# An eight-core transformer-block kernel: its front end rebuilt (loads, weight sums, q/k/v preparation, key fill)

## The chip, the cores and the metric

The kernel runs on all 8 cores of one Trainium2 chip, one batch element per core, with no traffic between cores. The metric is the device time in microseconds (us) of the slowest core. The kernel before takes 233.69 us (median of 3 runs, 232.2 to 233.87). Engines are called PE (TensorE, matrix products), PEld (its weight loads), DVE (VectorE), ACT (ScalarE), POOL (GpSimd) and SP (SyncE, which issues the loads).

## The reference

Each core computes, for its 512 tokens of 256 features, four blocks in turn, all steered by a condition vector of 64 numbers:

```python
# L0: gated MLP with quantised activations and a ternary down weight
h  = x * ((cond @ norm_w.T + 1) * rsqrt(mean(x*x) + 1e-6))
val, gate = split(h @ up_w.T)                 # 1024 + 1024 features
h  = val * gelu(gate)
y  = act_quant(h) @ weight_quant(down_w).T + x   # weight_quant needs mean(|down_w|) over the whole weight
# L1: adapter whose two 256x128 weights are generated from cond (16 MB of generator weights)
Wd_b = Wd + 0.1 * (cond @ Wdd.T + bdd);  Wu_b = Wu + 0.1 * (cond @ Wdu.T + bdu)
x  = y + relu(y @ Wd_b.T + bd) @ Wu_b.T + bu
# L2: attention (16 heads of 16) and SwiGLU, each behind gamma(cond) * rmsnorm(x) + beta(cond)
# L3: layer norm, plus tanh(cond @ lin_w.T + lin_b)
```

## The kernel before, in words

Features lie on the 128 partitions (KD = 2 groups), tokens along the free axis (KT = 4 tiles of 128). Nothing is scheduled by a planner: each engine has its own program, written out in order, and semaphores join them. An fp32 product is made from three fp32r passes over high and low parts, so each operand is first split: ACT writes the high part, DVE (or POOL) subtracts it from the raw value to get the low part.

The front end runs as follows. SP issues all loads on one queue: the condition (`cond`), the norm weight, x transposed (`xres`), the up weight in four pieces (`up_raw`), x by tokens (`xtok`), the down weight, then the 16 generator chunks of 1 MB (`chunk`, six buffers, so chunk 6 waits until chunk 0 is used). PE turns the condition into per-feature scales (`cond_products`), DVE scales x into `xs_f`, ACT and DVE split it and the up weight. Then a loop over the four token tiles n: PE makes the gate product (12 passes into `gate_ps`), the value product (12 passes into `val_ps`), transposes the quantised tile (`qT_ps`), and makes the down product of an earlier tile; ACT applies gelu; DVE multiplies, finds the row maximum and quantises. PE takes two chunks per turn of the loop (`generate`, L1007). The down weight's mean needs a sum over the weight: DVE reduces it (`wabs`, L698), one small product adds over partitions (L1080), and then DVE quantises the weight (L707 to L711).

After the loop the last tiles finish, the first generated weight is transposed, and the adapter's down product runs (`y_ps` L970). PE then takes the last chunks, with `keep_busy` products (L986) whose results nobody reads between the last ones. The second generated weight, the adapter's up product, the norm, and the q, k and v products follow, then attention.

POOL meanwhile fills constants: a memset of `kpad` (the padded keys, L404), then `sel`, `minus`, small copies, and `qring`. High parts of the x rows are written by a DVE copy (`high_x1`, L739).

## Time and profile before

| | |
|---|---|
| median of 3 runs | 233.69 us |
| span of the profiled execution, slowest core (core 0) | 230.2 us |
| between that span and the median | 3.5 us |
| spans of the eight cores | 222.1 to 230.2 us |
| PE busy | 196.2 us, 85% |
| DVE busy | 146.2 us, 64% |
| ACT busy | 107.4 us, 47% |
| POOL busy | 45.0 us, 20% |
| moved by DMA | 31.84 MB |

The table is the top of the profile's page. Busy time says how full an engine was, not whether it was waited for; for that one reads the chain of waits, which goes back from the last instruction to whatever released it. The span is counted from the first to the last instruction of the core; the device time also has what lies around it. The page gives no separate device time for the profiled execution, so it is taken as its span plus that 3.5 us.

### The profile page before, as it was taken

The page shows a single profiled execution, that of the slowest core. Times are in us where ns is not written, and L with a number is a line of the kernel's source. Part 1 is how long each engine was busy: PE and PEld are TensorE (multiplying, and loading weights), DVE is VectorE, ACT ScalarE, POOL GpSimd, SP SyncE. Part 2 cuts the span into 40 slices and gives each one's busy share as a digit, 9 for nine tenths or more (in the row PEclk, how much of TensorE's full clock was granted, in tenths as well). Part 3 has the DMA queues.
Part 4 walks back from the last instruction along what each step waited for, and adds up shares of the span by engine and source line. Part 5 has one row for each costly group of instructions (what it writes and reads, how often), then busy time and mean ns, then how long its engine had stood idle before and what let it go on. Part 6 is the DMA issues. An engine that isn't in the chain of part 4 may idle for free.

```text
span 230.2 us, 3094 instructions; the slowest of 8 cores (222.1 to 230.2 us)
## 1 busy us (share of the span) xinstructions
PE 196.2 (85%) x1152; PEld 130.8 (57%) x1152; DVE 146.2 (64%) x293; ACT 107.4 (47%) x167; POOL 45.0 (20%) x57
## 2 busy tenths in 40 slices
PE   0479469999976598899899999999999899999981
PEld 0476256676532323478556544434257799999950
DVE  0055389834677482666999866868047878888652
ACT  2067901303053001434289845776795565454362
POOL 6000000000119930002123490029900000000000
PEclk9999958999999799999999999999999999999997
DMA  5999999999599925946594000000000000000002
GB/s 126 214 307 250 328 314 314 325 346 280 201 278 288 423 95 165 383 185 137 195 201 62 1 1 4 2 0 1 4 0 0 3 0 0 4 0 4 0 0 91
DMA packets 11959, 31.84 MB, mean 138 GB/s; under 512 B 1140, under 2 KB 6172, under 8 KB 9896
## 3 DMA queue, kind: packets, MB, share of 16 engines
q1 hardware_dynamic: 10952, 30.26, 42.8%
q10 hardware_dynamic: 992, 1.38, 2.3%
q8 instruction: 9, 0.15, 0.3%
q14 instruction: 6, 0.05, 0.1%
HBM read 28.97 MB, written 2.62 MB: 137 GB/s over the span
## 4 chain that ended last, share of the span: by engine, by line
PE 58%; DVE 20%; DMA 8%; ACT 7%; SPq 4%; issue 1%; DVEq 0%; ACTq 0%
PE pair L970 19%; DVE mx L873 9%; DMA down_raw<-in_down_wT 8%; PE pair L1183 7%; PE gate_ps L970 5%; PE pair L1168 4%; SPq L319 4%; PE val_ps L970 4%; PE pair L1173 4%; PE gen_down_ps L1007 3%; PE gen_up_ps L1007 2%; DVE rows_hi L739 2%; PE y_ps L1057 2%; DVE xres L666 1%; ACT pbuf L456 1%
## 5 line engine op out<-in xcount | busy, mean ns | idle before, releaser
L873 DVE TENSOR_REDUCE mx<-pair 128x1 f32<-128x512 f32 x64 | 42.4, 688 | 10.6 <-PE pair L1168 10.3
L456 ACT ACTIVATE pbuf<-pair 128x1024 f32<-128x1024 f32 x32 | 32.3, 1025 | 18.7 <-PE pair L1178 9.5
L1168 PE MATMUL pair<-kpad,qring 128*128 128x512 f32 x64 | 28.5, 453 | 1.9 <-DVE mx L873 0.8
L1173 PE MATMUL pair<-qring,kpad 128*128 128x512 f32 x64 | 23.0, 411 | 0.7 <-ACT pbuf L456 0.7
L1168 PEld LDWEIGHTS pair<-kpad,qring 128*128 128x128 f32 x64 | 11.8, 187 | 19.5 <-DVE mx L873 16.1
L1183 PE MATMUL pair<-pbuf,vaug 128*32 128x512 f32 (+1 forms) x160 | 16.4, 515 | 0.0
L1173 PEld LDWEIGHTS pair<-qring,kpad 128*128 128x128 f32 x64 | 11.5, 188 | 6.4 <-ACT pbuf L456 2.8
L384 POOL TENSOR_TENSOR rows_lo<-xres,rows_hi 128x256 fp32r<-128x256 f32 x3 | 2.4, 805 | 62.8 <-DVE rows_hi L739 62.8
L442 POOL TENSOR_TENSOR diag<-neg_ident,mx 128x512 fp32r<-128x512 f32 x6 | 6.6, 1102 | 40.9 <-DVE mx L873 32.1
L456 ACT ACTIVATE qT<-qT_ps 128x1024 bf16<-128x1024 bf16 x4 | 4.1, 1024 | 20.3 <-PE qT_ps L1047 20.3
L456 ACT ACTIVATE p_hi<-pf 128x256 fp32r<-128x256 f32 x16 | 6.7, 418 | 12.2 <-DVE pf L666 12.2
L456 ACT ACTIVATE silu<-g,fb 128x256 f32<-128x256 f32 x16 | 8.1, 507 | 5.0 <-DVE g L940 5.0
L970 PE MATMUL gate_ps<-up_hi,xs_lo 128*128 128x512 f32 x16 | 8.8, 551 | 1.6 <-DVE up_lo L680 1.2
L456 ACT ACTIVATE gelu<-gate_ps,r 128x1024 f32<-128x1024 f32 x4 | 4.5, 1114 | 11.9 <-PE gate_ps L970 11.8
L970 PE MATMUL pair<-p_hi,fout_lo 128*128 128x256 f32 x32 | 9.3, 292 | 0.7 <-DVE p_lo L927 0.6
L970 PE MATMUL pair<-rows_hi,fgate_lo 128*128 128x258 f32 (+1 forms) x32 | 9.5, 298 | 0.0
L970 PE MATMUL pair<-rows_hi,fhid_lo 128*128 128x258 f32 (+1 forms) x32 | 9.1, 283 | 0.0
L970 PE MATMUL pair<-rows_hi,fhid_hi 128*128 128x258 f32 (+1 forms) x32 | 9.1, 283 | 0.0
L970 PE MATMUL pair<-rows_lo,fgate_hi 128*128 128x258 f32 (+1 forms) x32 | 9.0, 282 | 0.0
L970 PE MATMUL pair<-p_lo,fout_hi 128*128 128x256 f32 x32 | 9.0, 282 | 0.0
L970 PE MATMUL pair<-rows_hi,fgate_hi 128*128 128x258 f32 (+1 forms) x32 | 9.0, 282 | 0.0
L970 PE MATMUL pair<-p_hi,fout_hi 128*128 128x256 f32 x32 | 9.0, 282 | 0.0
(238 smaller groups left out, 489.2 us busy)
## 6 DMA issues: line engine op xcount, KB each, us to landing
chunk<-in_gen_w SPq DMA_DIRECT2D x16, 1024.0 KB, 14.9
up_raw<-in_up_wT SPq DMA_DIRECT2D x4, 512.0 KB, 11.5
down_raw<-in_down_wT SPq DMA_DIRECT2D x1, 1024.0 KB, 18.3
fgate_raw<-in_gate_wT SPq DMA_DIRECT2D x1, 1024.0 KB, 5.3
fhid_raw<-in_hid_wT SPq DMA_DIRECT2D x1, 1024.0 KB, 7.5
fout_raw<-in_out_wT SPq DMA_DIRECT2D x1, 1024.0 KB, 10.3
k_parts<-k_stage SPq DMA_DIRECT2D x2, 512.0 KB, 3.7
qring<-q_parts SPq DMA_DIRECT2D x3, 256.0 KB, 4.3
```

Source lines behind the costliest of these rows:

```text
L319: sp.dma_start(dst, src).then_inc(S[name], 16)
L384: return g.tensor_tensor(out, a, b, ALU.subtract)
L442: g.tensor_tensor(diag[hd % 2][:], neg_ident[:].unsqueeze(1).broadcast_to([P, KT, P]), mx[:, KT * hd:KT * (hd + 1)].unsqueeze(2).broadcast ...
L456: return nc.scalar.activation(out, in_, fn, **kw)
L739: v.tensor_copy(h_hi[:, :, cols], xres[:, :, cols]).then_inc(S["x1_hi"], 1)
L873: v.tensor_reduce(mx[:, n:n + 1], mx_ps[:, qt % 2], AX, ALU.max).then_inc(S["mx"], 1)
L970: ins = mm(out, s(k), m(k), start=first and n == 0, stop=last and n == len(steps) - 1)
L1007: ins = mm(gen_ps[part][32 * c:32 * (c + 1)], cond[:, i], chunk[j % NBUF][:, c], start=i == 0, stop=i == ROUNDS - 1)
L1057: ins = mm(y_ps[:, 0:D], qT[:, k], dq[:, k], start=k == 0, stop=k == KF - 1)
L1168: mm(mx_ps[:, qt % 2], qring[:, hd // 2, qt * P:(qt + 1) * P], kpad[:, hd, :], start=True, stop=True) \
L1173: return mm(st_ps[kt // 2][:, kt % 2], kpad[:, hd, kt * P:(kt + 1) * P], qring[:, hd // 2, :], start=True, stop=hd >= EARLY)
L1183: ins = mm(out[AUG * c:AUG * (c + 1)], vaug[:, kt, GH * G + c, :], pbuf[:, (GH * G + c) % NSLOT, kt, cs], start=kt == 0, stop=kt == KT - 1)
```

## The change

- **Loads.** The host lays x, the up, down, q, k, v, output and feed-forward weights out by partition, so each load takes one contiguous row of 4 to 8 KB per partition instead of several rows of 1 to 4 KB. The order on SP's queue changes: up pieces 0 and 1 come before x by tokens; bias, base and the small vectors come behind chunk 3, the other seven condition weights (issued by ACT at the start before) behind chunk 5, and q/k/v, now one load, behind chunk 15.
- **Condition.** Only a column of 128 numbers is loaded; DVE spreads it into `cond`. PE multiplies the norm weight at the start, and the other seven in turn n = 3 of the loop instead of at the start.
- **Warm-up products.** PE runs 12 products of zeros ahead of the condition products and 12 behind them, into a bank that is overwritten.
- **Splits.** ACT writes the high part of the scaled x straight from `xres` (scale in the activation), per feature group; DVE gets the low part in one instruction per group. `xs_f` is gone.
- **Tables.** ACT's function tables are preloaded: sqrt at the start, gelu behind the root; tanh moves behind the loop.
- **Down weight's sum.** DVE's reduction moves from ahead of the loop to behind the first tile's multiply; PE's small product moves behind the gate product of n = 1.
- **q/k/v preparation.** High parts go from DVE to ACT, the low part of k to POOL, those of q and v stay on DVE but move; the beta products leave the loop (q, k: behind the second generated weight's transposes; v: between the q/k products). The q/k products start on feature group 0 as soon as that group is ready.
- **Key fill.** The one memset of `kpad` becomes six.
- **Keep-busy.** Three of the last chunks that had no `keep_busy` products behind them get four each; the four behind the second transposes go.

PE's program from its start to the first products (`cond_ps`-type products write `y_ps` and `gen_down_ps`). Before:

```order
L980 MATMUL y_ps<-cond,condw 128x1 [waits cond_loaded,norm_loaded]
L980 MATMUL y_ps<-cond,condw 128x1
L980 MATMUL gen_down_ps<-cond,condw 128x1 [waits condw_loaded]
L980 MATMUL gen_down_ps<-cond,condw 128x1 x13
L970 MATMUL gate_ps<-up_hi,xs_lo 128x512 [waits up_lo,xs_lo,consts]
```

Now:

```order
L1020 MATMUL gate_ps<-warm 128x512 [waits warm]
L1020 MATMUL gate_ps<-warm 128x512 x11
L1009 MATMUL y_ps<-cond_col,condw 128x1 [waits col_loaded,norm_loaded]
L1009 MATMUL y_ps<-cond_col,condw 128x1
L1020 MATMUL gate_ps<-warm 128x512 x12
L999 MATMUL gate_ps<-up_hi,xs_lo 128x512 [waits up_lo,xs_lo]
```

The fourteen products that waited for the seven condition weights are gone from here, and 24 products of zeros stand around the two that are left.

DVE's program around the first tile's multiply (`h`), before:

```order
L695 RECIPROCAL r<-rms 128x4 [waits rms]
L698 TENSOR_REDUCE wabs<-down_raw 128x1 [waits down_loaded]
L700 TENSOR_SCALAR wmean<-y_ps 128x1 [waits wsum]
L702 RECIPROCAL wrec<-wmean 128x1 [waits wq_chain]
L703 TENSOR_SCALAR wdq<-wmean 128x1
L666 SCALAR_TENSOR_TENSOR h<-val_ps,r,gelu 128x1024 [waits gelu,val_done]
L760 TENSOR_REDUCE amax<-h 128x1 [waits h]
```

Now:

```order
L701 RECIPROCAL r<-rms 128x4 [waits rms]
L703 TENSOR_TENSOR up_lo<-up_raw,up_hi 128x1024 [waits up_hi] x2
L679 SCALAR_TENSOR_TENSOR h<-val_ps,r,gelu 128x1024 [waits gelu,val_done]
L709 TENSOR_REDUCE wabs<-down_raw 128x1 [waits down_loaded]
L783 TENSOR_REDUCE amax<-h 128x1 [waits h]
L785 TENSOR_SCALAR amax<-amax 128x1 [waits qchain]
L787 RECIPROCAL arc<-amax 128x1 [waits qchain]
L714 TENSOR_SCALAR wmean<-y_ps 128x1 [waits wsum]
```

The reduction, and with it the wait for the down weight's load, now stands behind `h`.

POOL's program from the last row part to the constants of attention, before:

```order
L384 TENSOR_TENSOR rows_lo<-xres,rows_hi 128x2x128 [waits x1_hi] x3
L404 MEMSET kpad 128x6144 [waits val_done]
L407 MEMSET sel 128x1536 [waits x1]
L408 MEMSET minus 8x512
L414 CAST sel<-ident 128x32 [waits fills]
```

Now:

```order
L386 TENSOR_TENSOR rows_lo<-xres,rows_hi 128x2x128 [waits x1_hi] x3
L407 MEMSET kpad 128x1024 [waits val_done]
L407 MEMSET kpad 128x1024 x5
L410 MEMSET sel 128x1536 [waits x1]
L411 MEMSET minus 8x512
L417 CAST sel<-ident 128x32 [waits fills]
```

The fill of 6144 columns is six fills of 1024, one right behind the other; nothing else on POOL moved here.

The diff, cut to its core:

```diff
+KFILL = (NH - 2 * SPREAD_PAIRS) // 2
...
+WARM = (12, 12)
...
-            load(cond[:], dram["cond"], "cond_loaded")
+            load(cond_col[:], dram["cond_col"], "col_loaded")
             load(condw[:, 0], dram["cond_w"][0], "norm_loaded")
-            load(xres[:], dram["xT"].rearrange("(k p) t -> p k t", p=P), "xT_loaded")
-            for n in range(4):
-                load(up_raw[:, :, up_cols(n)], dram["up_wT"][:, up_cols(n)].rearrange("(k p) n -> p k n", p=P),
-                     f"up{n}_loaded")
-                if n == 0:
-                    load(xtok[:], dram["x"].rearrange("(t p) d -> p t d", p=P), "x_loaded")
-            load(down_raw[:].rearrange("p (k n) -> p k n", k=KF), dram["down_wT"].rearrange("(k p) n -> p k n", p=P),
-                 "down_loaded")
+            load(xres[:], dram["xT"], "xT_loaded")
+            load(up_raw[:, 0], dram["up_wT"][0], "up0_loaded")
+            load(up_raw[:, 1], dram["up_wT"][1], "up1_loaded")
+            load(xtok[:], dram["x"], "x_loaded")
+            load(up_raw[:, 2], dram["up_wT"][2], "up2_loaded")
+            load(up_raw[:, 3], dram["up_wT"][3], "up3_loaded")
+            load(down_raw[:], dram["down_wT"], "down_loaded")
             for j in range(NCHUNK):
                 load_chunk(j)
-                if j == 1:
-                    for n in "qkv":
-                        load(raw_w[n][:], dram[f"w{n}T"].rearrange("(k p) n -> p k n", p=P), "qkv_loaded")
+                if j == 3:
                     load(base[:], dram["gen_base"], "base_loaded")
-                    load(bias[:], dram["gen_bias"], "bias_loaded")
-            load(raw_w["o"][:], dram["woT"].rearrange("g p n -> p g n"), "wo_loaded")
+                    load(bias[:], dram["gen_bias"], "base_loaded")
+                    load(vecs[:], dram["vec"], "vecs_loaded")
+                if j == 5:
+                    load(condw[:, 1:8], dram["cond_w"][1:8].rearrange("m c d -> c m d"), "condw_loaded")
+            load(qkv_raw[:], dram["qkv_w"], "qkv_loaded")
+            load(raw_w["o"][:], dram["woT"], "wo_loaded")
...
-            g.memset(kpad[:, 2 * SPREAD_PAIRS:].bitcast(F32), 0.0).then_inc(S["fills"], 1)
+            for hd in range(2 * SPREAD_PAIRS, NH, 2):
+                g.memset(kpad[:, hd:hd + 2].bitcast(F32), 0.0).then_inc(S["fills"], 1)
...
+            pool.wait_ge(S["fills"], KFILL + 3)
+            pool.wait_ge(S["q"], KT)
+            pool.wait_ge(S["w_hi"], 2)
+            sub(w_lo["k"][:], raw_w["k"][:], w_hi["k"][:].bitcast(F32)).then_inc(S["wk_lo"], 1)
...
+            nc.scalar.preload_act_table_set("sqrt_and_others")
+            act.wait_ge(S["cv_norm"], 1)
+            act.wait_ge(S["xT_loaded"], 16)
+            for k in range(KD):
+                f(xs_hi[:, k], xres[:, k], ACT.Copy, scale=cv[:, C_NORM, k:k + 1]).then_inc(S["xs_hi"], 1)
...
+            high_up(0, 0, 1)
+            high_up(0, 1, 2)
+            high_up(1, 0, 2)
...
+            nc.scalar.preload_act_table_set("gelu_and_others")
+            high_up(2, 0, 2)
+            high_up(3, 0, 2)
...
+            act.wait_ge(S["qkv_loaded"], 16)
+            for n in "qkv":
+                f(w_hi[n][:], raw_w[n][:], ACT.Copy).then_inc(S["w_hi"], 1)
...
+            for i, (n, k0, k1) in enumerate(((0, 0, 1), (0, 1, 2), (1, 0, 2), (2, 0, 2), (3, 0, 2))):
+                if i == 3:
+                    dve.wait_ge(S["rms"], 1)
+                    v.reciprocal(r0[:], rms[:]).then_inc(S["r0"], 1)
+                dve.wait_ge(S["up_hi"], i + 1)
+                v.tensor_tensor(up_lo[:, n, k0:k1], up_raw[:, n, k0:k1], up_hi[:, n, k0:k1].bitcast(F32), ALU.subtract) \
+                    .then_inc(S["up_lo"], 1)
...
                 stt(h[:], val_ps[:], pv(r0, n), gelu[:], ALU.mult, ALU.mult).then_inc(S["h"], 1)
+                if n == 0:
+                    down_scale()
...
+                if n == 0:
+                    down_factors()
+                    dve.wait_ge(S["wq_chain"], 3)
...
-                if n == 2:
+                if n == 3:
+                    beta_constants()
                     later_constants()
-                if n == 3:
-                    beta_shares()
...
-            parts_of_weights()
             generated(1)
             low_generated(1)
+            low_weight(0, "q")
+            beta_shares()
...
+            def warm_up(count):
+
+                for _ in range(count):
+                    mm(gate_ps[:, 0:L], warm[:], warm[:].unsqueeze(1).broadcast_to([P, KT, P]), start=True, stop=True)
+
+            pe.wait_ge(S["warm"], 1)
+            warm_up(WARM[0])
             pe.wait_ge(S["norm_loaded"], 16)
-            pe.wait_ge(S["cond_loaded"], 16)
+            pe.wait_ge(S["col_loaded"], 16)
             cond_products(norm_ps, 0, 1)
-            pe.wait_ge(S["condw_loaded"], 16)
-            cond_products(cond_ps, 1, 8)
+            warm_up(WARM[1])
...
+            def value_beta():
+                pe.wait_ge(S["beta"], KD)
                 for k in range(KD):
                     ins = mm(bv_ps, beta_b[:, k], raw_w["v"][:, k], start=k == 0, stop=k == KD - 1)
                 ins.then_inc(S["bqk_ps"], 1)
...
-                up(gate_ps, FF, n, 1).then_inc(S["gate_done"], 1)
+                up(gate_ps, n, 0).then_inc(S["gate_done"], 1)
+                if n == 1:
+                    pe.wait_ge(S["consts"], 11)
+                    pe.wait_ge(S["down_abs"], 1)
+                    mm(y_ps[:, D:D + 1], ones[:], wabs[:], start=True, stop=True).then_inc(S["wsum"], 1)
...
+                up(val_ps, n, 2).then_inc(S["val_done"], 1)
+                if n == 3:
+                    pe.wait_ge(S["condw_loaded"], 16)
+                    cond_products(cond_ps, 1, 8)
...
-            generate(NCHUNK - 3 - taken[0])
+            while taken[0] < NCHUNK - 3:
+                generate(1)
+                keep_busy(4, spare)
             for count in (4, 4, 2):
                 generate(1)
                 keep_busy(count, spare)
             turn_generated(1)
-            keep_busy(4, spare)
+            beta_products()
...
-            pe.wait_ge(S["w_lo"], 3)
-            pe.wait_ge(S["h_lo"], KD)
+            pe.wait_ge(S["w_lo"], 1)
+            pe.wait_ge(S["bqk"], 1)
             for i, (n, m) in enumerate(QK):
-                product(qk_ps[n, m], (cut(w_hi[n], m * P, P), cut(w_lo[n], m * P, P)), moving, range(KD)) \
-                    .then_inc(S["qk_ps"], 1)
+                for k in range(KD):
+                    if i == 0:
+                        pe.wait_ge(S["h_lo"], k + 1)
+                    if i == 1 and k == 0:
+                        pe.wait_ge(S["wk_lo"], 1)
+                    ins = product(qk_ps[n, m], (cut(w_hi[n], m * P, P), cut(w_lo[n], m * P, P)), moving, (k,),
+                                  k == 0, k == KD - 1)
+                ins.then_inc(S["qk_ps"], 1)
                 if i == 1:
-
+                    value_beta()
...
+        "up_wT": rows(t(a["L0_cond_up_w"])).reshape(P, KD, 4, L)[:, :, [2, 3, 0, 1]].transpose(2, 0, 1, 3),
+        "down_wT": rows(t(a["L0_cond_down_w"])).reshape(P, KF * D), "gen_w": gen_w,
+        "gen_base": both(a["L1_cond_Wd"], a["L1_cond_Wu"]), "gen_bias": both(a["L1_cond_bdd"], a["L1_cond_bdu"]),
```

## Rows read from the trace of the kernel before

**Rows 1.** Spans and granted TensorE clock of the cores.

```profile
core 0: 230.2 us, clock 0.971
core 1: 223.0 us, clock 0.981
```

**Rows 2.** Chain of waits of core 0: start us, duration us, what.

```profile
9.99 18.27 DMA down_raw<-in_down_wT
28.29 2.30 DVE wabs L698
31.46 5.16 PE gate_ps L970 x12
...
42.12 2.82 PE gate_ps L970 x12
...
49.77 1.68 PE gen_up_ps L1027 x16
51.45 0.97 PE gen_up_ps L1030 x4
...
71.38 5.07 DVE rows_hi L739
...
83.96 0.97 PE pair L986 x4
```

**Rows 3.** Timeline of the first 28 us: start, duration, engine, line, op; idle and releaser.

```profile
0.74 0.20 POOL L386 MEMSET ones<- 128x128 f32 x1 [0.29 <-POOLq L1410]
...
8.81 1.01 PE L980 MATMUL y_ps<-cond,condw 64*128 64x1 f32 x4 [8.81 <-DMA condw<-in_cond_w]
13.40 1.06 ACT L456 ACTIVATE xs_hi<-xs_f 128x1024 fp32r<-128x1024 f32 x1 [9.96 <-DVE xs_f L674]
15.64 0.42 ACT L456 ACTIVATE sqtok<-xtok 128x256 f32<-128x256 f32 x1 [0.24 <-DMA xtok<-in_x]
...
17.68 2.21 ACT L456 ACTIVATE up_hi<-up_raw 128x1024 fp32r<-128x1024 f32 x2
22.49 1.28 ACT L456 ACT_TABLE_LOAD   x1
22.50 1.23 DVE L680 TENSOR_TENSOR up_lo<-up_raw,up_hi 128x1024 fp32r<-128x1024 f32 x1 [1.36 <-ACT up_hi L456]
23.78 0.30 ACT L456 ACTIVATE rms<-ssq,eps 128x4 f32<-128x4 f32 x1
```

**Rows 4.** Stretches of core 0: PE, PEld, DVE, ACT, POOL busy; granted clock, DMA share, GB/s.

```profile
4.00:12.00 8.00, 3.19 (x15) 3.19 (x16) 0.16 (x1) 0.00 (x0) 0.58 (x1) 1.00 0.95 208
12.00:24.00 12.00, 10.66 (x36) 8.73 (x37) 7.22 (x10) 8.60 (x15) 0.00 (x0) 1.00 0.95 284
32.00:48.00 16.00, 16.00 (x81) 10.25 (x80) 12.61 (x20) 3.25 (x3) 0.00 (x0) 0.87 0.98 320
31.50:35.80 4.30, 4.30 (x10) 3.43 (x11) 4.13 (x10) 0.00 (x0) 0.00 (x0) 0.50 1.04 331
72.80:77.30 4.50, 0.00 (x0) 0.00 (x0) 4.40 (x3) 0.15 (x1) 4.50 (x5) 0.98 0.95 391
77.40:80.20 2.80, 2.80 (x6) 1.77 (x6) 0.00 (x0) 0.00 (x0) 2.74 (x18) 0.50 1.00 422
```

**Rows 5.** The same columns for core 1.

```profile
4.00:12.00 8.00, 5.71 (x27) 5.71 (x27) 2.84 (x5) 2.86 (x6) 0.58 (x1) 1.00 1.03 315
```

**Rows 6.** Timeline of POOL and DVE around the key fill.

```profile
68.76 0.29 DVE L739 CAST rows_hi<-xres 128x256 fp32r<-128x256 f32 x1 [1.31 <-ACT xres L456]
69.75 5.22 POOL L404 MEMSET kpad<- 128x6144 f32 x1
74.91 1.38 POOL L407 MEMSET sel<- 128x1536 f32 x1
```

**Rows 7.** Timeline of DVE: small constants, and low parts ahead of the q/k products.

```profile
59.08 0.65 DVE L721 TENSOR_TENSOR w<-vecs 128x2 f32<-128x2 f32 x1
93.96 1.41 DVE L666 SCALAR_TENSOR_TENSOR rows_lo<-xres,cv,rows_hi 128x512 fp32r<-128x512 f32 x2
```

More of the change, by code:

```diff
@@ L211, in build @@
         beta_b = at("beta_b", [P, KD, P])
+        warm = at("warm", [P, P], BF16, over="beta_b")
         dn_f = at("dn_f", [P, L])
@@ L666, in stt @@
                 return v.scalar_tensor_tensor(out=out, in0=in0, scalar=scalar, in1=in1, op0=op0, op1=op1)
+            v.memset(warm[:], 0.0).then_inc(S["warm"], 1)
+            flat = cond[:].rearrange("p i m -> p (i m)")
+            v.memset(flat, 0.0).then_inc(S["warm"], 1)
+            dve.wait_ge(S["warm"], 2)
+            dve.wait_ge(S["col_loaded"], 16)
+            for s in range(2):
+                rows = slice(C * s, C * (s + 1))
+                v.tensor_copy(flat[rows, s:s + 34 * (ROUNDS - 1) + 1:34],
+                              cond_col[rows].broadcast_to([C, ROUNDS])).then_inc(S["cond_set"], 1)
             dve.wait_ge(S["cond_ps"], 1)
@@ L1225, in _ @@
             maxima_upto(2)
+            pe.wait_ge(S["w_lo"], 2)
             values(0)
```

192 lines of the change are left out of this document (85 added, 107 removed).

## The prediction

> **What bounds the kernel now.** I looked at the cores first. Core 0 spans 230.2 us, core 1 only 223.0 [rows 1], so the slowest core loses something that the others do not, and the metric follows that core. The chain of waits of core 0 says where: it begins with the load of the down weight, issued at 9.99 and landed 18.27 us later, goes on through DVE's sum over it (2.30, from 28.29) and PE's small product, and only at 31.46 does the second gate product start [rows 2]. From there to the norm behind the adapter it is nearly all PE, one product after another. Two things stand out in that stretch. The gate product at 31.46 takes 5.16 us, the one at 42.12 only 2.82 for the same 12 passes: the granted clock was 0.50 in the first, the 1.2 GHz level [rows 2, 4]. And at 71.38 a DVE copy of 256 columns takes 5.07 us [rows 2]. Beside it [rows 6] POOL's memset of the keys runs from 69.75 to 74.97 and the next one to 76.29; the copy ends at 76.44. It sat out both. PE waits meanwhile, and its next six passes again run at clock 0.50 (2.80 us) [rows 4]. No chunk load stands in this chain.
>
> The sum is made against the profiled execution: span 230.2 plus 3.5 us around it, which is 233.7 and equals the median of the runs.
>
> **Start to the second gate product (31.46 before).** The chain is rebuilt by hand. The warm memset releases PE at about 1.2 (estimate: POOL's first constant starts at 0.74 and takes 0.2 [rows 3], and DVE's has nothing to wait for either). Twelve 512-column products at the 1.2 GHz level take 12 x 0.43 = 5.2 (5.16 for 12) [rows 2], to 6.4; the norm products 1.0 [rows 3] and DVE's scale 0.2 give 7.6. ACT then works without a break: high x 1.06, two up pieces 2.2 (with two more starts, 0.3), to 11.2; four squares with their reads 2.1 (15.64 to the pieces at 17.68), root 0.30, gelu table 1.28, to 15.0; third up piece 1.1, DVE's low part 1.23 [rows 3]: the value product starts at about 17.5, its second half is ready at 18.6. The first gate product runs at about 10.4 to 13.8, hidden under ACT. So PE idles some 3.6 us. Before, the stretch of 4.5 us without a product was followed by clock 0.50 [rows 4], and the product at 31.46, behind the wait for the down weight, ran at 0.50 too. Between products back to back it stayed up. 3.6 is nearer to 4.5, so I price the value product at 5.2 instead of 2.8; the other end is 2.4 less. It ends at 22.7, and the second gate product starts there: **gain 8.8**, and being behind a full product, it runs in 2.8 instead of 5.16: **gain 2.4**.
>
> Do the loads come in time? Needed are: x by tokens (2.16 MB into the queue) at 11.2, up piece 3 (2.7 MB) at 15.0, piece 4 (3.2 MB) at 16.1, the down weight (4.3 MB) at 24. From 3 us on at 320 GB/s [rows 4] they land at 9.8, 11.4, 13.0 and 16.4. Hidden, all of them. If that cover goes, x by tokens is late first.
>
> **The down weight's sum.** Behind the first multiply DVE starts it at 24.1 and ends at 26.4; PE ends the gate product at 25.5, waits 0.9 and makes the small product, 0.6 (between the sum's end at 30.59 and the gate product lie 0.87 with its releases [rows 2]): **cost 1.5**. DVE's quantisation then ends near 34, 3 us behind the second value product, and the tile's multiply with it; PE has the chunk, the transposes and the third gate product (1.0 + 0.6 + 2.8) to do before it asks for that tile. Hidden; without that cover 3.
>
> **Loop.** The q/k/v beta products leave turn 2: 1.68 + 0.97 = **gain 2.65** [rows 2]. The seven condition weights enter turn 3: 28 one-column passes at 1.68/16 = 0.105 [rows 2]: **cost 2.9**. Their load stands behind chunk 5, lands near 40, is asked for near 50. DVE's constants now wait for tanh, which waits for ACT's last evacuations, and what is queued behind them is the residual of the last tile, which PE waits for. The five small instructions take about 1.2 (0.65 for the first two [rows 7]), some of it beside PE's down product: **cost 0.75**, ends 0 and 1.5.
>
> **Key fill.** Six parts of 5.22/6 = 0.87 [rows 6]. The copy must wait at least for the part that runs, at most for all six and `sel`. The nearest row is the one wait there is: it sat out the running memset and the next, and then got in although a third stood behind them. By that pattern it waits for the rest of one part and one more, 1.3 on average; 5.07 less 0.29 for the copy itself (the one at 68.76 [rows 6]) less 1.3: **gain 3.5**, ends 0 and 4.7. PE's pause before the adapter's product shrinks to about 1.5, so its six passes take 1.4 instead of 2.80 [rows 4]: **gain 1.4**. The Trainium skill (SBUF — State Buffer, section on the two sides and their ports) says that GpSimd and VectorE share one port pair under a lock held for a whole instruction, by whichever starts first. By that alone the copy would wait for one part, 0.4 on average, and the time would be 0.9 less; the row, with two memsets sat out, says otherwise.
>
> **Last chunks.** Twelve more keep-busy products, three times 0.97 [rows 2]: **cost 2.9**, unless PE would wait for chunks there anyway. The beta products for q and k (1.68) replace four keep-busy (0.97) under the wait for the second generated weight's low part.
>
> **q/k products.** The value's beta product enters between them (0.97 [rows 2]); DVE's low part of q and a small copy stand ahead of the residual (0.1 left over); starting on group 0 saves one of two low parts, 1.41/2 = 0.7 [rows 7]: **cost 0.4**. High parts on ACT and k's low part on POOL run beside work that is longer. Attention and what follows is untouched.
>
> Sum: 8.8 + 2.4 - 1.5 + 2.65 - 2.9 - 0.75 + 3.5 + 1.4 - 2.9 - 0.4 = 10.3. 233.7 - 10.3 = **223.4 us**. Core 1, which started its second gate product some 8 us sooner, gains only what stands behind that point and ends within 1 us of core 0; so the gain is one of the slow cores, and the cores come together.
>
> **Rivals.**
> *Fill as one block.* Back to back, the six memsets let the copy in only behind `sel`. For: between the keys' memset and `sel` nothing got in. Against: something did ahead of the copies behind `minus`. Then the 3.5 and the 1.4 are lost: 228.3. Chance 0.2.
> *Clock holds, or the fill lets go at once.* The 3.6 us pause costs nothing (-2.4), the copy waits for one part (-0.9): 220.1. For: the 4.5 us without a product had still read clock 0.98 itself [rows 4], so the level had only just fallen. Chance 0.22.
> *The loads come no faster.* Core 0 moved only 208 GB/s from 4 to 12 us, but core 1 had 315 with the same short rows [rows 4, 5]: the two together may share a limit, whatever the layout. At 208 the x by tokens lands at 13.4, 2.2 late, and all behind it: 225.6. Chance 0.15. The Trainium skill (DMA: Bandwidth & Descriptors, Specifications) asks only 512 bytes a transfer for line rate; by it the old rows of 1 and 2 KB were long enough, which is this case. Core 1 agrees, core 0 does not.
> *Chunks become the bound.* 22.0 MB must land before the last chunk's product, which the sum puts at 76. At 320 GB/s that is at 72; at 284, core 0's rate from 12 to 24 [rows 4], it is at 80.5: 4.5 later, 228. The buffers do not hold it back, since each chunk's slot is free before the stream reaches it. Chance 0.1.
> *Slower.* PE's clock stays at the lower level through the loop, since DVE is now later than PE and pauses are more: six products from the second gate on at 5.2 instead of 2.8 cost 2.4 each. It decides from the fifth (10.3/2.4); six make 223.4 + 14.4 = 237.8. Against: before, the clock rose within the product at 31.46 and stayed. Chance 0.03.
> *Forecast as summed.* Chance 0.3.
>
> **Numbers.** Predicted 223.4. The range takes in the two single-fault cases at 228 and the fast one, with the fill and clock ends: 218.5 to 229. A measurement of this kernel can tell about 1% from no change, 2.3 us. Only the slow case, and three faults at once, reach that line (two, as 228.3 + 2.2, stay under 231.4): faster 0.95, same 0.02, slower 0.03.
>
> **What would show it.** The second gate product of the slowest core at 20 to 23 us and in 2.8; the value product before it at 5.2 (clock) or 2.8; the L766 copy of the last tile at 0.9 to 2.0 us, 5 if the fill is one block; the adapter's six passes in 1.5; PE not waiting for a DMA at the last chunks; core spans within 3 us of each other. The prediction is wrong if PE waits for loads before 15 us, if the chunks end the chain, or if the copy still takes 5.

## The result: no faster, where 10 us were forecast

Over 20 runs of each the changed kernel took 233.49 us (232.22 to 235.15) and the kernel before 232.97 (228.89 to 234.34). The ratio of the comparison is 1.0114, 95% interval 1.0076 to 1.0152; the two medians alone give 1.002. So the change bought nothing and cost something between nothing and 1.5%. Some executions of any kernel are longer at a lower granted clock, and the ratios in this document leave such slow runs out, most of them of the kernel before, so that a ratio can lie up to 1.5% above what the medians give. Forecast were 223.4, and a chance of 0.95 for faster; that is wrong.

The spans and granted clocks of the cores in the profiled execution after the change (compare [rows 1]):

```profile
core 0: 230.5 us, clock 0.941
core 1: 229.5 us, clock 0.959
core 2: 221.6 us, clock 0.973
core 3: 228.3 us, clock 0.958
core 4: 223.0 us, clock 0.960
core 5: 230.6 us, clock 0.958
core 6: 229.6 us, clock 0.959
core 7: 228.7 us, clock 0.959
```

Six cores lie close together at 228 to 231, and two are some 8 us shorter. Before, they were spread over 222 to 230. Core 5 is the slowest, so the chain is read there. Its rows answer to [rows 2] (start us, duration us, what):

```profile
3.39 9.84 DMA xtok<-in_x
...
19.40 4.63 PE val_ps L999 x12
...
33.57 2.82 PE gate_ps L999 x12
...
42.99 2.75 PE gate_ps L999 x12
...
50.57 3.21 PE gen_up_ps L1009 x28
53.79 1.24 PE gen_down_ps L1042 x8
...
57.48 1.87 PE y_ps L1097 x8
59.34 1.87 PE gen_down_ps L1042 x8
...
65.83 6.26 DVE rows_hi L766
...
73.02 2.90 PE y_ps L999 x6
75.92 1.87 PE gen_up_ps L1042 x8
77.79 1.24 PE pair L1015 x4
```

The second gate product starts where the first value product ends, at 19.40 + 4.63 = 24.03, and not at 31.46 any more. The gate product of n = 2 starts 8.55 us sooner, that of n = 3 11.2 sooner (42.99 against 54.19). Then all of it is handed back, in three places that these rows show. The condition products are followed by products that take nearly twice their time: 1.87 for a down product that takes 0.89 in the turn before. The copy of `x1_hi` takes 6.26 us, 1.2 *more* than before. And the last chunks have more keep-busy products behind them, the first of them at a low clock. The last chunk ends at 87.9 in both kernels.

The stretches of core 5 in which the clock matters (PE, PEld, DVE, ACT, POOL busy; granted clock, DMA share, GB/s; compare [rows 4]):

```profile
19.40:24.10 4.70, 4.70 (x14) 3.69 (x15) 1.12 (x2) 0.64 (x1) 0.00 (x0) 0.64 1.02 340
50.40:53.70 3.30, 3.30 (x29) 3.20 (x28) 2.98 (x6) 0.00 (x0) 0.00 (x0) 1.00 1.03 343
53.80:61.80 8.00, 6.95 (x44) 3.03 (x44) 3.68 (x10) 1.30 (x2) 0.68 (x1) 0.57 0.66 237
73.00:76.00 3.00, 2.98 (x10) 1.98 (x14) 0.00 (x0) 0.04 (x1) 2.94 (x18) 0.50 0.97 270
```

During the condition products the clock still reads 1.00; over the 8 us behind them it reads 0.57. In the kernel before it read 1.00 in all eight cores from 50 to 64 us; here it is below 1.00 somewhere in that stretch in all eight.

The copy and GpSimd beside it, in core 5 (timeline; compare [rows 6]):

```profile
65.19 5.42 POOL L407 MEMSET kpad<- 128x1024 f32 x6
65.83 6.25 DVE L766 CAST rows_hi<-xres 128x256 fp32r<-128x256 f32 x1 [0.55 <-ACT xres L462]
70.55 1.38 POOL L410 MEMSET sel<- 128x1536 f32 x1
```

and in core 2:

```profile
63.56 5.56 POOL L407 MEMSET kpad<- 128x1024 f32 x6
64.19 1.35 DVE L766 CAST rows_hi<-xres 128x256 fp32r<-128x256 f32 x1 [0.55 <-ACT xres L462]
```

In both cores the copy begins 0.63 us behind the start of the first fill. In core 5 it ends at 72.08, which is 0.15 behind the end of `sel` (70.55 + 1.38): it waited through all six fills and `sel`. In core 2 it got in between two fills. Core 4 got in one fill sooner (0.45 us), the other six took 6.23 to 6.25. Cores 2 and 4 are the two short ones.

### The profile page after: what moved, and what is told of

The parts are those of the page before. It is cut to its first block, busy times and chain, and to the rows that moved or that the text cites. A ratio compares the mean times of both kernels' runs of the same rounds, so it can differ in the third digit from the quotient of the medians.

```text
span 230.6 us, 3166 instructions; the slowest of 8 cores (221.6 to 230.6 us)
## 1 busy us (share of the span) xinstructions
PE 203.6 (88%) x1184; PEld 129.6 (56%) x1184; DVE 147.2 (64%) x293; ACT 106.7 (46%) x170; POOL 46.2 (20%) x63
## 4 chain that ended last, share of the span: by engine, by line
PE 62%; DVE 20%; ACT 8%; DMA 4%; issue 2%; SPq 1%; DVEq 0%; ACTq 0%
PE pair L999 19%; DVE mx L902 9%; PE pair L1233 7%; PE val_ps L999 6%; DMA xtok<-in_x 4%; PE pair L1218 4%; PE pair L1223 4%; PE gen_down_ps L1042 4%; PE gen_up_ps L1042 3%; DVE rows_hi L766 3%; PE pair L1015 3%; PE gate_ps L999 2%; PE y_ps L1097 2%; PE gen_up_ps L1009 1%; ACT pbuf L462 1%
## 5 line engine op out<-in xcount | busy, mean ns | idle before, releaser
L462 ACT ACTIVATE pbuf<-pair 128x1024 f32<-128x1024 f32 x32 | 32.4, 1026 | 18.6 <-PE pair L1228 9.4
L462 ACT ACTIVATE qT<-qT_ps 128x1024 bf16<-128x1024 bf16 x4 | 4.1, 1024 | 24.6 <-PE qT_ps L1087 24.6
L999 PE MATMUL val_ps<-up_hi,xs_lo 128*128 128x512 f32 x16 | 7.4, 460 | 4.2 <-DVE up_lo L703 4.2
L1015 PE MATMUL pair<-ident_b 128*128 128x512 bf16 x41 | 10.7, 389 | 0.0
L679 DVE SCALAR_TENSOR_TENSOR h<-val_ps,r,gelu 128x1024 f32<-128x1024 f32 x4 | 5.1, 1282 | 8.3 <-PE val_ps L999 8.3
L1042 PE MATMUL gen_down_ps<-chunk,cond 128*32 128x512 f32 x64 | 9.6, 676 | 0.0
L1042 PE MATMUL gen_up_ps<-chunk,cond 128*32 128x512 f32 x64 | 9.2, 660 | 0.0
## 6 DMA issues: line engine op xcount, KB each, us to landing
chunk<-in_gen_w SPq DMA_DIRECT2D x16, 1024.0 KB, 15.4
```

Of the source, the lines that this page charges most:

```text
L462: return nc.scalar.activation(out, in_, fn, **kw)
L679: return v.scalar_tensor_tensor(out=out, in0=in0, scalar=scalar, in1=in1, op0=op0, op1=op1)
L999: ins = mm(out, s(k), m(k), start=first and n == 0, stop=last and n == len(steps) - 1)
L1015: mm(bank, ident_b[:], ident_b[:].unsqueeze(1).broadcast_to([P, KT, P]), start=True, stop=True)
L1042: ins = mm(gen_ps[part][32 * c:32 * (c + 1)], cond[:, i], chunk[j % NBUF][:, c], start=i == 0, stop=i == ROUNDS - 1)
```

## The experiments

Twelve kernels ran, in three groups of four on one chip each (e1 to e4, e5 to e8, e9 to e12); the kernel before ran beside each group at 231.99, 231.24 and 232.55. Each entry gives the time (median), the ratio to the kernel before in the same group, and what the profiled cores show. Times within a group compare directly. Ratios of different groups compare only roughly, since the kernel before behind them differs by over 1%: in the third group alone, e9's 233.32 with 1.018 puts it at 229.2, e12's 222.96 with 0.9587 at 232.6. "Loop's end" is the end of the last down product, "last chunk" the end of the last chunk's product, both the middle of the eight cores. They stand at 64.4 and 82.5 in the kernel before, at 62.8 and 86.4 in the changed one.

**e1: the fills wait for the last copy.**

```diff
+            pool.wait_ge(S["x1_hi"], KT)
             for hd in range(2 * SPREAD_PAIRS, NH, 2):
                 g.memset(kpad[:, hd:hd + 2].bitcast(F32), 0.0).then_inc(S["fills"], 1)
```

> The changed kernel, with one wait added on GpSimd: the six key fills start only when the last x1_hi copy has been made, so nothing of GpSimd can run beside the copy of qT. Theory A (the copy that should have come between two fills waited through all six of them, the select and the subtraction in six of the eight cores, 6.2 us, and through one or two in the other two cores, 0.45 and 1.35 us): every core now behaves as those two, the copy at about 0.3 us, the adapter's passes at 1.6 us and not 2.9, the spans of all cores at 222 to 225 and the time about 8 us under the changed kernel's 233.5, near 225. Theory B (the path is closed elsewhere and the two short cores are short for another reason): the copy shrinks, the last chunks or the keys' preparation take the time back, and the time stays within 2 us of 233.5. Theory C: the fills now run beside the adapter's passes and the low parts of VectorE, and take 3 to 5 us there, so the time is 229 to 232.

Measured: 225.69 us, ratio 0.9747 (0.9618 to 0.9876). The copy takes 0.29 in all eight cores, the adapter's passes 1.66, the spans are 219.1 to 222.0, the last chunk ends at 77.7. Theory A. From the rows: copy 6.25 - 0.29 = 6.0, passes 2.90 - 1.66 = 1.2, first chunk and keep-busy 1.1, together 8.3, and the ratio fell by 0.0367, which is 8.5 us. (The quoted text names the copy's operand wrongly as qT; it is the last x1_hi copy. The rows above show that the wait ends with `sel`, not with the memset of `minus` behind it, which the text calls the subtraction.)

**e3: the same wait in the kernel before.**

> The kernel before, with the same wait added: its single key fill starts after the last x1_hi copy. Theory A (the copy of qT, 5.07 us, is waiting for the fill's end and is worth 0.29 by itself, and the clock for the passes behind it is then at its upper level): 4.8 us and 1.4 us off, about 227. Theory B: the fill then lands on the low parts behind the adapter and costs there what it cost before, so within 1 us of 233. If both this kernel and the changed one with the wait are faster than their parents by about the same, the six-part fill was worth nothing and the rest of the change must be judged between those two kernels: by the changed kernel's checkpoints it should then be a few us ahead at the second gate product and level at the end of the last chunk.

Measured: 228.45, ratio 0.9779 (0.9639 to 0.9919). Theory A in its mechanism: copy 0.29 in all cores, and the loop's end at 62.4, beside 62.2 in e1. So with the collision out of both, the cores stand level there in the middle; the change's lead of 4.6 us at the end of the last value product (49.6 against 54.2) is spent on the condition products and what runs behind them. The slowest cores differ by more: 57.7 against 51.6 at that product. By the ratio it gained 5.1 us of the 6 expected, by the medians 3.5: PE now waits for chunks in all eight cores, 1.5 to 3.6 us in each. With the wait in both kernels, what the rest of the change is worth is not settled: 0.3% by the ratios, far inside their intervals, 2.8 us by the medians.

**e4: the six fills in the kernel before, and nothing else.**

> The kernel before with nothing changed but the key fill, which is in six parts. Theory A (between parts VectorE gets in only by luck, and the slowest core is nearly always one that waited through all six, the select and the subtraction, 1.2 us more than through the single fill): 0 to 1.5 us slower, 233 to 234.5, with some single cores 4 to 6 us shorter than the rest. Theory B (the parts do let the copy in, and what was lost in the changed kernel was lost by the other edits): the copy falls to 1.4 us in all cores and the time to about 229.5.

Measured: 227.07, ratio 0.9784 (0.9678 to 0.989): 5 us faster, which neither theory said. The copy took 0.36 us in five cores and 5.26 in three:

```profile
62.17 5.56 POOL L406 MEMSET kpad<- 128x1024 f32 x6
63.80 0.36 DVE L741 CAST rows_hi<-xres 128x256 fp32r<-128x256 f32 x1 [0.51 <-ACT xres L458]
```

```profile
62.99 5.42 POOL L406 MEMSET kpad<- 128x1024 f32 x6
64.62 5.26 DVE L741 CAST rows_hi<-xres 128x256 fp32r<-128x256 f32 x1 [0.51 <-ACT xres L458]
```

(Core 5 and core 2; both copies begin 1.63 us behind the first fill.) Theory A's lottery is there, but I had its price wrong. The metric follows the slowest core, and in this kernel the cores reach the copy from 62.5 to 68.8 us. A core that loses 5 us there need not be the slowest if it came early, and here the two last cores were among the five that got in: the slowest is core 4 (225.9), which came in the middle, at 65.5, and lost; core 1, which came at 68.7 and got in, has 225.5. In the changed kernel the cores come to the copy within 3 us of each other, so it is enough that one of eight loses, and in the profiled execution six did.

**e9: one fill in the changed kernel.**

```diff
-            for hd in range(2 * SPREAD_PAIRS, NH, 2):
-                g.memset(kpad[:, hd:hd + 2].bitcast(F32), 0.0).then_inc(S["fills"], 1)
+            g.memset(kpad[:, 2 * SPREAD_PAIRS:].bitcast(F32), 0.0).then_inc(S["fills"], KFILL)
```

> The changed kernel with the key fill put back into one memset. In the kernel before the copy began 1.6 us behind the fill's start, in the changed one it begins 0.6 us behind it. Theory A (fill, select and copy form one block, and the six parts only open a rare chance): the copy takes 5.07 + 1.0 = 6.1 us in all eight cores, no core is spared, and the time is that of the changed kernel, 233.5, within 1 us. Theory B (the six parts themselves made the block longer): the copy takes about 5.1 us and the time is 1.2 us less. Theory C (the six parts are what cost the changed kernel its gain): 3 us less or more.

Measured: 233.32, ratio 1.018 (1.0121 to 1.0238). Theory A in its time, and nearly in its copy. The copy takes 6.05 us in six cores and 6.50 in two, and no core is short (227.7 to 230.8). In the two it waited through `minus` as well and ended 0.15 behind that. By the medians of the group the time is 1.003 of the kernel before's. Core 0:

```profile
62.54 5.22 POOL L406 MEMSET kpad<- 128x6144 f32 x1
63.18 6.05 DVE L765 CAST rows_hi<-xres 128x256 fp32r<-128x256 f32 x1 [0.55 <-ACT xres L461]
67.70 1.38 POOL L409 MEMSET sel<- 128x1536 f32 x1
```

The copy ends at 69.23, again 0.15 behind the end of `sel`, as it did before the change (76.44 against 76.29 [rows 6]). So 1.0 of the 1.2 us that the copy grew by is that it begins 0.64 behind the fill and not 1.63, and 0.2 is that six fills take longer than one.

**e7: a gap between the fills.**

```diff
             for hd in range(2 * SPREAD_PAIRS, NH, 2):
+                pool.wait_ge(S["fills"], (hd - 2 * SPREAD_PAIRS) // 2)
                 g.memset(kpad[:, hd:hd + 2].bitcast(F32), 0.0).then_inc(S["fills"], 1)
```

> The changed kernel with a wait of GpSimd on the end of each key fill before it starts the next one; the wait ahead of all six is left out. Theory A (VectorE gets in between two instructions of GpSimd only where the second is not already waiting to start, and the semaphore's round trip gives it that moment): the copy takes 0.3 to 1.4 us in all eight cores, never 6.2, and the time is about 8 us under the changed kernel, near 226. Theory B (which of the two engines gets in is settled by phase or by chance, gap or none): still some cores with 5 to 6 us, and the time near 233.

Measured: 225.05, ratio 0.9812 (0.9768 to 0.9856). Theory A. The copy takes 0.46 or 0.47 in all eight cores, and begins where it always did:

```profile
64.97 6.19 POOL L408 MEMSET kpad<- 128x1024 f32 x6
65.61 0.46 DVE L767 CAST rows_hi<-xres 128x256 fp32r<-128x256 f32 x1 [0.55 <-ACT xres L463]
```

The six fills take 6.19 and not 5.42: 0.15 of gap behind each of five. That gap is the whole edit, and where six cores of eight lost before, none does.

**e2: without the three extra groups of keep-busy products.**

```diff
-            while taken[0] < NCHUNK - 3:
-                generate(1)
-                keep_busy(4, spare)
+            generate(NCHUNK - 3 - taken[0])
```

> The changed kernel without the three groups of four keep-busy products behind the early ones of the last chunks. Theory A (they are plain work on TensorE's path, 12 products of about 0.23 us, and the first group longer at the 1.2 GHz level): 2.9 to 3.5 us come off, near 230.3. Theory B (they hold the clock up): without them the granted clock in the stretch from 79 to 88 us falls below what it is now, the chunks between take longer, and the time is within 1 us of 233.5 or above it. Theory C: the q product behind them waits for VectorE's and ScalarE's chain of the adapter in any case, and nothing changes though TensorE shows an idle gap of about 3 us.

Measured: 230.15, ratio 0.9924 (0.9882 to 0.9966), 0.019 or 4.4 us under the changed kernel's; by the medians it is 3.3. In core 5, which waited 6.70 us at its copy, the stretch from the start of the adapter's product to the end of the last chunk is 11.2 us long, in core 5 of the changed kernel 14.9. Theory A, but only while PE is late. In the four cores whose copy had got in (1.34 us), PE was earlier and waited 1.8 to 2.7 us for a load in the same place.

**e5: the condition products spread over the turn** (added to e1).

```diff
             up(gate_ps, n, 0).then_inc(S["gate_done"], 1)
+            cond_piece(n, 1)
...
             up(val_ps, n, 2).then_inc(S["val_done"], 1)
-            if n == 3:
-                pe.wait_ge(S["condw_loaded"], 16)
-                cond_products(cond_ps, 1, 8)
+            cond_piece(n, 4)
```

> The changed kernel with the wait ahead of the fills, and its 28 one-column condition products cut into seven groups of four that stand between the other products of the last turn, not in one block of 3.2 us. Theory A (the block is what the clock falls behind: in the changed kernel all eight cores show a granted clock below 1.0 somewhere from 50 to 64 us, in the kernel with the fills' wait alone six of eight, in the kernel before none): the clock stays at 1.00 from 50 to 64 us in all cores, the stretch from the end of the last value product to the end of the last down product, which is 12.6 us in the middle of the cores with the fills' wait alone, shrinks by the 3.2 that now stand before it and by the clock's 1 to 2.4 more, and the time is 1 to 2 us under that kernel's 225.7. Theory B (the clock fell for the pauses of PE in that stretch, where it waits for ACT's evacuations, or for nothing that order changes): same clock, same time within 0.7 us. Theory C: the group of four between the gate and the down product delays something else, 1 us slower.

Measured: 223.42, ratio 0.9726 (0.9649 to 0.9803), beside e1's 0.9747; the two ran in different groups, and their intervals overlap, so the time alone decides nothing. The profile does: from 50 to 64 us the clock reads 1.00 in all eight cores, in e1 below 1.00 in five (not six, as the quoted text has it), and the loop ends at 61.0 and not 62.2. The same stretch in a core of e1 (core 1) and of e5 (core 0):

```profile
54.00:64.00 10.00, 8.69 (x62) 4.29 (x55) 4.02 (x16) 3.45 (x7) 0.68 (x1) 0.66 0.65 226
```

```profile
54.00:64.00 10.00, 9.50 (x83) 5.07 (x80) 7.44 (x27) 5.35 (x10) 2.45 (x4) 1.00 0.95 303
```

Theory A for the clock: it can fall behind the block of 28 one-column products and the pauses that come after it (not in every core: three of e1 kept it), and did not fall in any core of e5, where the same 28 stand in groups of four among other products.

**e6: products in PE's early pause** (added to e1; `GAP` is 16).

```diff
+            if n == 0:
+                for _ in range(GAP):
+                    mm(val_ps[:, 0:L], warm[:], warm[:].unsqueeze(1).broadcast_to([P, KT, P]), start=True, stop=True)
```

> The changed kernel with the wait ahead of the fills, and 16 bf16 products of 512 columns on constants (3.5 us) between the first gate and the first value product, where PE idles 3.9 us. Theory A (the pause is what the clock falls behind, 0.52 to 0.82 from 18 to 26 us in all eight cores): the value product takes 2.8 us and not 4.1 to 4.6, the second gate product starts 1.3 to 1.9 us sooner and the time is about 1.5 us under 225.7. Theory B: the products end later than the up weight's low part and only delay the value product by as much as they give, no difference. Theory C: the start of the gate product depends on loads and ScalarE by then, the clock holds and the next wait (down weight's sum, h) takes the gain.

Measured: 224.60, ratio 0.9785 (0.9731 to 0.9838). The clock from 18 to 26 us reads 1.00 in all eight cores (0.52 to 0.82 in e1), and the last value product ends at 48.3, 1.35 sooner: theory A up to there. Then the loop's end stands at 62.8, 0.5 *later* than in e1, because the clock behind the condition products is at 0.50 to 0.79 from 50 to 54 us in six of the eight cores. The gain was real and was given back behind the condition products, in a place of its own.

**e8: all four edits.**

> The changed kernel with all four edits: the wait ahead of the fills, no three extra groups of keep-busy products, the condition products spread, the 16 products in the early pause. If each loss is a loss of its own, the gains add: 8 + 3 + 1.5 + 1.5 = 14 us under the changed kernel, 219 to 221. If the end of the last chunk is bound by something else by then (the chunk loads: 22 MB at 325 GB/s are in at 71 us, and the last chunk would be wanted at about 70), the time stays near 223 and PE waits for a DMA there.

Measured: 222.69, ratio 0.9691 (0.9593 to 0.979). The clock holds from 18 to 64 us in seven of the eight cores, the loop ends at 59.8, the earliest of all. In core 6 it fell although the condition products stand in groups of four: PE had waited 0.85 us for the load of their weights, up to 43.7, and soon behind the first two groups the stretch reads (columns as above):

```profile
46.00:50.00 4.00, 4.00 (x15) 2.09 (x8) 0.03 (x1) 0.00 (x0) 0.68 (x1) 0.50 1.00 336
```

But 14 us under the changed kernel it is not: 0.0423 of ratio, 9.9 us. PE waits for chunks in all eight cores; core 0 (timeline, in brackets the idle time and what ended it):

```profile
70.86 1.06 PE L1044 MATMUL gen_up_ps<-chunk,cond 128*32 128x512 f32 x8 [1.37 <-DMA chunk<-in_gen_w]
...
74.34 1.07 PE L1044 MATMUL gen_up_ps<-chunk,cond 128*32 128x512 f32 x8 [1.44 <-DMA chunk<-in_gen_w]
```

The last chunk ends 15.8 us behind the loop's end; in e5, with twelve keep-busy products more, it was 15.4. The second theory: by now the chunk loads set that time, and the keep-busy products stand in front of a wait.

**e10: short rows in the new order** (on e1; x, the up and the down weight loaded through the old layout).

```diff
-            load(xtok[:], dram["x"], "x_loaded")
+            load(xtok[:], dram["x"].rearrange("(t p) d -> p t d", p=P), "x_loaded")
```

> The changed kernel with the wait ahead of the fills (225.7 us), its loads of x, of the up and of the down weight laid out as in the kernel before, in rows of 1 and 2 KB, in the new order. Theory A (the long rows make the loads even and fast, and with them the cores): the spread of the cores at the end of the last value product goes from 3 us back to about 8, the slowest stands some 4 us later, 229 to 230. Theory B (the chip's eight cores share a limit and rows of 1 KB reach it as well): the start of the first value product stays at 18.4 in the middle of the cores within 0.7 us, the spread at 3, the time within 1 us of 225.7.

Measured: 226.74, ratio 0.9743 (0.9678 to 0.9808), e1's 0.9747. Theory B in its main point: the spread of the cores at the end of the last value product is 2.9 us as in e1. Their middle stands 1.0 later, a bit more than the 0.7 allowed, and three of the eight moved only 169 to 214 GB/s from 8 to 12 us, where e1's slowest moved 291. The time is 1.05 us over e1's; the ratios are level, but belong to different groups. So the long rows are worth about 1 us at that point, and whether that reaches the time four runs do not settle. In the profiled executions the loop's end stands 2.3 later than in e1 (64.5 against 62.2); the 1.3 beyond that 1.0 arise behind the last value product, where the clock read below 1.00 in all eight cores and in e1 in five.

**e11: the condition weights' load at the start again** (on e1).

```diff
+            act.dma_start(condw[:, 1:8], dram["cond_w"][1:8].rearrange("m c d -> c m d")).then_inc(S["condw_loaded"], 16)
             nc.scalar.preload_act_table_set("sqrt_and_others")
```

> The changed kernel with the wait ahead of the fills, the load of the seven condition weights (0.46 MB) issued by ScalarE at the very start, as in the kernel before, and not behind chunk 5. Theory A (this load beside the first ones is what kept some cores back in the kernel before): x by tokens lands 1.4 us later (0.46 MB at 320 GB/s) in all cores or much later in some, the first value product starts 1.4 to 5 us later, the time is 227 to 230. Theory B: ScalarE's squares wait less than that and the loads behind it give it back, within 1 us of 225.7.

Measured: 229.30, ratio 0.9856 (0.9796 to 0.9916), 3.6 us above e1 and 2.6 above e10, which ran in the same group. Theory A, the "much later in some": ScalarE's high part of x starts at 11.9 to 13.6 us in four cores (12.65 in core 5) and by 9.0 in the others, in e1 by 7.9 in all, and the spread at the end of the last value product is 5.6 us (49.6 to 55.2) instead of 2.9. This one load of 0.46 MB costs the slowest core 3.6 us at that point and widens the spread by 2.7. The kernel before's spread there is 8.6, 5.7 more than e1's, so this load accounts for about half of that; no run shows the other half. ScalarE in core 5 of this kernel, then of e1:

```profile
12.65 1.33 ACT L461 ACTIVATE xs_hi<-xres,cv 128x512 fp32r<-128x512 f32 x2 [9.88 <-DMA xres<-in_xT]
```

```profile
7.87 1.33 ACT L463 ACTIVATE xs_hi<-xres,cv 128x512 fp32r<-128x512 f32 x2 [5.83 <-DMA xres<-in_xT]
```

**e12: no warm-up products** (on e5, `WARM = (0, 0)`).

> The changed kernel with the wait ahead of the fills and the condition products spread (223.4 us), without the 24 warm-up products. Theory A (ScalarE's first work waits for x by features, which lands near 7.4, so neither the 5.3 us of the first twelve ahead of the norm product nor their absence is seen; the first gate product may run at the 1.2 GHz level, hidden beside ScalarE): within 0.7 us. Theory B (the warm-ups hold the norm product back by 2 us and with it everything): 1.5 us faster. Theory C (the clock stays at the 1.2 GHz level through the first value and second gate product for lack of them): 2.4 us slower or more.

Measured: 222.96, ratio 0.9587 (0.9528 to 0.9647). By its time theory A (223.42 for e5). The first gate product runs in passes of 0.63 and not 0.39, hidden beside ScalarE; the first value product starts at 18.6 (18.7), the loop ends at 60.7 (61.0). The 24 warm-up products buy nothing here. The ratio is lower than e5's, with a kernel before that was slower in that group; whether there is a gain of a fraction of a microsecond the runs do not tell.

## Why the prediction was wrong, step by step

Differences between core 0 before and core 5 after; they add up to -0.4, the spans being 230.2 and 230.6.

| Step | Predicted | Measured |
|---|---|---|
| Start to second gate product | +8.8 | +7.4 (31.46 to 24.03) |
| It runs at full clock; small product behind it | +0.9 | +1.2 |
| q/k/v beta products out | +2.65 | +2.65 |
| Condition products, constants, to the copy | -3.65 | -5.7 |
| Copy under the fill | +3.5 | -1.2 |
| The adapter's six passes | +1.4 | 0 |
| Last chunks, keep-busy | -2.9 | -4.35 |
| From the last chunk to the first scores | -0.4 | -0.4 |
| Behind them | 0 | 0 |

**"Key fill: gain 3.5" and "six passes: gain 1.4" failed, and with them the sign of the result.** I argued that the copy waits "for the rest of one part and one more", since by [rows 6] it had sat out the running memset and the next. I read the place where it got in as a count of instructions; e9 and the rows of core 5 show that a copy that misses the first openings waits to the same place, whether one or six fills stand ahead. Of the 29 copies in the profiled cores that waited through the fills (the kernel before, the changed one, e2, e4, e9), 26 ended 0.15 us behind the end of `sel` and 3 (two of e9, one of e2) 0.15 behind `minus`. The 11 of 24 copies that got in between six fills without a gap did so behind the first or the second, none behind a later one. This was the first rival, "fill as one block", with 0.2.

That rival was also too cheap: it let the copy keep its 5.07. The fill's wait for `val_done` was met at 50.6; in POOL's order it stands behind the third row part, which needs the third x1_hi copy. In the changed kernel the five small constants, which wait for tanh (`tb`), stand ahead of that copy on DVE. Core 5 after the change:

```profile
62.74 0.38 ACT L462 ACTIVATE xres<-y_ps 128x256 f32<-128x256 f32 x1
63.01 0.48 ACT L462 ACTIVATE tb<-cv,vecs 128x1 f32<-128x1 f32 x2
63.59 0.16 DVE L748 TENSOR_TENSOR w<-vecs 128x2 f32<-128x2 f32 x1 [1.61 <-ACT tb L462]
64.20 0.29 DVE L766 CAST rows_hi<-xres 128x256 fp32r<-128x256 f32 x1
64.57 0.68 POOL L386 TENSOR_TENSOR rows_lo<-xres,rows_hi 128x256 fp32r<-128x256 f32 x1 [3.74 <-DVE rows_hi L766]
```

and core 0 before it:

```profile
68.35 0.38 ACT L456 ACTIVATE xres<-y_ps 128x256 f32<-128x256 f32 x1
69.14 0.68 POOL L384 TENSOR_TENSOR rows_lo<-xres,rows_hi 128x256 fp32r<-128x256 f32 x1 [1.33 <-DVE rows_hi L739]
```

The third copy starts 1.08 us behind the end of the third residual and not 0.03 (68.76 [rows 6] against 68.73), so the fill starts that much later, while the last residual is hardly held up. The last copy therefore finds nearly the whole fill before it, which is 1.0 of its 1.2 us. The forecast never worked that distance out, and it looked for the price of the constants at the last residual. No run has the constants elsewhere, so this is read from the rows, not tried.

The Trainium skill (SBUF — State Buffer, on the two sides and their ports) has VectorE and GpSimd hold the shared ports for one instruction. The trace agrees where there is a gap of 0.15 us between the GpSimd instructions (e7: 0.46 us in all eight cores), and in e4's five cores (0.36). It does not always agree where the next GpSimd instruction follows at once: in six of the changed kernel's eight cores the copy waited through seven of them. The measurement decides.

**"Cost 2.9" for the condition products was right in itself (3.21) and failed in what it leaves behind.** I priced them as passes and asked what clock they would meet, not what clock would follow them. Behind them the down product and the chunks ran 0.2 to 1.0 us longer each, 2.5 in all. The 0.75 for the constants did not come at the place that it was put down for; they cost their 1.0 at the fill. Where the 28 stand together (the changed kernel, e1, e2, e6, e7, e9, e10, e11) the clock held at 1.00 from 50 to 64 us in 11 of 64 profiled cores, where they stand in groups of four (e5, e8, e12) in 23 of 24. So it is in the main their standing together, though neither is without exception. I had an effect of the clock only in the rival "Slower", over the whole loop, where it did not come.

**"Cost 2.9" for keep-busy was 4.35.** Of the 1.45 more, 1.1 is that the first chunk and the first group still ran at the low clock (1.87 and 1.24); e1, where the copy is short, has that back. The rest is that a chunk between keep-busy groups takes 1.00 and one among chunks 0.92.

**"Gain 8.8" was 1.4 too high.** x by tokens landed at 13.2, not 9.8. I let the queue run at 320 GB/s from 3 us; core 5 moved 266 from 4 to 8 and 305 from 8 to 12. The pause before the value product grew to 4.2 us, the price of 5.2 for that product was about right (4.63, clock 0.64), and e6 shows the pause as its cause. That the gain belongs to the slow cores held. That "the cores come together" held up to the copy, which they reach within 2.5 us of each other, and failed behind it: the spans go from 221.6 to 230.6, where 3 us of spread were forecast. The credit that I gave to the layout belongs for the larger part elsewhere: 1.0 us in the middle of the cores to the rows (e10), 3.6 in the slowest to the load taken off the second queue (e11).

**Chunks as the bound** did not come at the changed kernel's pace; waits for chunks came in e2, e3, e4 and e8, in the cores where PE was earlier. No step allowed for what the change does to chance: with the cores level, one loser among eight is enough. Over the 20 runs 31 of 160 cores had a span under 225.5 us, up to three in a run and never all eight, so by the spans each run had a loser. That reading is argued from the spans; the profile shows the copies of one execution.

**Open:** what makes the copy get in or not. The winners and losers above begin at the same distance from the fill to 0.01 us. Nor did I try why the wait of most losers ends with `sel`, where another memset follows as well, and not with a later fill.

The fastest kernels are e8 (222.69) and e12 (222.96), 8.6 and 9.6 us under the kernel before of their groups and both more than 10 under the changed kernel's 233.49; they keep the new front end and keep the copy out of the fills.

## What to carry to other kernels

In this kernel a long fill on GpSimd beside a short copy on VectorE cost all that was left of the fill and the memset behind it. Cutting the fill in parts let the copy in in 11 of 24 cores; with a gap between the parts it got in in all eight, and one wait on a semaphore makes that gap. A wait on the copy itself keeps the two apart altogether. What stands ahead of a fill decides how much of it the copy meets. When cores are made level, every loss that strikes some of them by chance counts in full, so a front-end change and a lottery behind it have to be judged together. Small one-column products did better between large ones than in a block, and such a block is priced with the products behind it.

## What the runs showed of the hardware

- A VectorE copy that takes 0.29 us alone took 5.06 to 6.70 us in 29 cores beside GpSimd memsets that follow one another at once, 0.36 to 1.35 in 11 others, and 0.46 or 0.47 in all eight with 0.15 us between the memsets.
- A load of 0.46 MB on a second queue at the start (e11 against e1) held ScalarE's first use of x back by 4.8 us in core 5, and to 11.9 us or later in four of eight cores, for a load that at 320 GB/s would take 1.4 (estimate).
- 28 one-column products at clock 1.00 (3.2 us, PE busy throughout) were followed by 8 us at a mean of 0.57 in core 5 of the changed kernel; some fall from 50 to 64 us stands in 53 of 64 cores with such a block and in 1 of 24 with the same products in groups of four.
